# First-layer weights and the distance embedding as one full-width transfer each, with new orders, in a vision transformer on eight cores

### What is the reference?

```python
h = tokens + pos_embed
# attention 1, x = layernorm(h)
q, k, v = (jnp.einsum('bse,hed->bhsd', x, w) for w in (w_q, w_k, w_v))
logits = jnp.einsum('bhqd,bhkd->bhqk', q, k) * d ** (-0.5)
emb_sum = rel_emb[..., 0].sum(axis=-1)          # 199 distances a head
logits = logits + emb_sum[:, clip(k - q, -99, 99) + 99]
h = h + jnp.einsum('bhsd,hde->bse', softmax(logits) @ v, w_o)
# attention 2, x = layernorm(h): qkv of 12 heads, layernorm of q and k, softmax, gates, projection
h = h + o @ proj_w + proj_b
```

### What was edited?

The host lays each first-layer weight out as 128 rows of 1152: the first 768 columns are rows 0 to 127, the last 384 columns hold rows 128 to 191, the left half of their columns in partitions 0 to 63 and the right half in partitions 64 to 127. One transfer brings a weight, and each weight has its own place in `qk2`. The low rows are copied in halves, so that there are twice as many instructions of half the width. The 199 distances are laid out as 112 and 87 rows beside each other and come in one transfer instead of three. All five lists have a new order; of them only the stretches of the first 40 us are shown here, while the rest exchanges neighbours over the whole kernel.

```diff
--- before.py
+++ after.py
 PE_WORK = """
-tok:0.0 tok:1.0 x1t:0.0 warm_up2:0.0 turn_rel:0.0 tok:2.0 tok:3.0 x1t:1.0 x1t:2.0 warm_up3:0.0 x1t:3.0 v1:0.0
+tok:0.0 tok:1.0 x1t:0.0 warm_up2:0.0 turn_rel:0.0 tok:2.0 tok:3.0 x1t:1.0 x1t:2.0 x1t:3.0 warm_up3:0.0 v1:0.0
...
 DVE_WORK = """
-positions:0.0 new_h:0.0 normalise1:0.0 new_h:1.0 sum_distances:0.0 split_lo1:0.0 sum_distances:0.1
-normalise1:1.0 extend_distances:0.0 w1_low:0.0 new_h:2.0 new_h:3.0 split_lo1:1.0 normalise1:2.0 normalise1:3.0
-w1_low:0.1 split_lo1:2.0 split_lo1:3.0 v_copy:0.0 w1_low:0.2 v_copy:0.1 head_means:0.0 maxes:a0.0 maxes:a0.1
+positions:0.0 new_h:0.0 normalise1:0.0 new_h:1.0 split_lo1:0.0 sum_distances:0.0 sum_distances:0.1
+normalise1:1.0 w1_low:0.0 extend_distances:0.0 new_h:2.0 new_h:3.0 split_lo1:1.0 normalise1:2.0 normalise1:3.0
+w1_low:0.1 split_lo1:2.0 scale_affine:0.0 split_lo1:3.0 v_copy:0.0 w1_low:0.2 v_copy:0.1 head_means:0.0
+maxes:a0.0 maxes:a0.1 maxes:a0.2 maxes:a0.3 recip:a0.0 head_means:0.1 recip:a0.1 recip:a0.2 maxes:a0.4 new_h:4.0
...
 SP_WORK = """
-first_pos:0.0 load_x:0.0 first_tok:0.0 store_positions:0.0 load_x:1.0 first_rel:0.0 load_x:2.0 first_wv:0.0
-move_h:0.0 load_x:3.0 move_h:1.0 load_positions:2.0 load_positions:3.0 first_wq:0.0 first_wk:0.0
-write_distances:0.0 load_w2:0.0 read_distances:0.0 load_w2:0.1 load_wo:0.0 load_x:4.0 load_biases:0.0 load_x:5.0
-load_positions:4.0 load_positions:5.0 move_h:2.0 load_x:6.0 move_h:3.0 move_bias:0.0 load_positions:6.0
...
+first_pos:0.0 first_tok:0.0 load_x:0.0 store_positions:0.0 load_x:1.0 first_rel:0.0 first_wv:0.0 load_x:2.0
+load_x:3.0 load_positions:3.0 load_positions:2.0 move_h:1.0 move_h:0.0 first_wq:0.0 move_h:2.0 load_biases:0.0
+first_wk:0.0 write_distances:0.0 load_w2:0.0 read_distances:0.0 load_w2:0.1 load_x:4.0 move_h:3.0
+load_positions:4.0 load_wo:0.0 load_positions:5.0 load_x:5.0 load_x:6.0 move_bias:0.0 load_positions:6.0
...
-STAGED_AT = [slice(n * AH * AD, (n + 1) * AH * AD) for n in (2, 3, 0)]
-REL_AT = slice(AH * AD, 2 * AH * AD)
+W1_STAGED = AH * AD + AH * AD // 2
 W2_ORDER = [1, 0]
 BIAS_ROW, ONES_ROW = 64, 96
 W2_ROWS = (128, BIAS_ROW + 1)
 W2_HALF = [slice(0, W2_W // 2), slice(W2_W // 2, W2_W)]
-REL_1 = 2 * MAX_DIST - 1 - 128
-REL_PARTS = [(0, 0, 128), (1, 0, 64), (1, 64, REL_1)]
+REL_ROWS = (112, 2 * MAX_DIST - 1 - 112)
 
 
 SKEWED = 16
@@ -610,10 +608,10 @@
 
 
         stage_a = qk2[:, 0:2, :].rearrange("p t e -> p (t e)")
-        stage_c = values[:, 0:4 * V_W]
+        stage1 = [qk2[:, :, :].rearrange("p t e -> p (t e)")[:, n * W1_STAGED:(n + 1) * W1_STAGED] for n in range(3)]
         stage2 = (stage_a[:, 0:W2_W], late[:, 0:W2_W])
         setup_mean = h1b[2][:, 0:2 * 2 * FH].rearrange("p (n h) -> p n h", n=2)
-        rel_rows = [st[:, REL_AT].rearrange("p (h d) -> p h d", h=AH) for st in (stage_a, stage_c)]
+        rel_rows = [values[:, n * AH * AD:(n + 1) * AH * AD].rearrange("p (h d) -> p h d", h=AH) for n in range(2)]
         rel_sum = h1b[3][:, 0:2 * AH].rearrange("p (n h) -> p n h", n=2)
         rel_rep = h1b[3][:, 64:64 + 2 * COPIED * AH].rearrange("p (n c h) -> p n c h", n=2, c=COPIED)
         ext = probt[0][0:COPIED * AH, :, :].rearrange("p t k -> p (t k)")[:, 0:ext_w]
@@ -717,12 +715,17 @@
             eng.tensor_tensor(w2[2 * i + 1][rows, cols], stage2[i][rows, cols], w2[2 * i][rows, cols].bitcast(F32),
                               ALU.subtract).then_inc(s_w2lo[i], 1)
 
+        def w1_half(k, half):
+
+            at = (2 * k + half) * (AH // 2) * AD
+            return slice(at, at + AH // 2 * AD)
+
         def w1_pairs(k, tile, staged):
 
             if k == 2:
                 return [(tile, staged)]
-            chunks = tile.rearrange("e (g c r) -> e g c r", g=GROUPS, c=IN_GROUP)
-            heads = staged.rearrange("e (g h d) -> e g h d", g=GROUPS, h=IN_GROUP + 1)
+            chunks = tile.rearrange("e (g c r) -> e g c r", c=IN_GROUP, r=AD + THIRD)
+            heads = staged.rearrange("e (g h d) -> e g h d", h=IN_GROUP + 1, d=AD)
             return [(chunks[:, :, :, 0:AD], heads[:, :, 0:IN_GROUP, :]),
                     (chunks[:, :, :, AD:], heads[:, :, IN_GROUP, :].rearrange("e g (c r) -> e g c r", c=IN_GROUP))]
 
@@ -823,15 +826,11 @@
 
             def load_rel():
 
-                for i, a, b in REL_PARTS:
-                    sp.dma_start(rel_rows[i][a:b, :, :].rearrange("r h d -> r (h d)"),
-                                 rel_emb[128 * i + a:128 * i + b, :]).then_inc(s_rel, 16)
+                sp.dma_start(values[0:REL_ROWS[0], 0:2 * AH * AD], rel_emb).then_inc(s_rel, 16)
 
             def load_w1(n):
 
-                k, w = ((2, w_v), (0, w_q), (1, w_k))[n]
-                for dst, a, b in ((stage_a, 0, 128), (stage_c, 128, DIM)):
-                    sp.dma_start(dst[0:b - a, STAGED_AT[k]], w[a:b, :]).then_inc(s_stage1[n], 16)
+                sp.dma_start(stage1[n], (w_v, w_q, w_k)[n]).then_inc(s_stage1[n], 16)
 
             def load_w2(i, a, b):
 
@@ -981,11 +980,9 @@
 
                 pe.wait_ge(s_rel_sum, 2)
                 m = COPIED * AH
-                nc.tensor.transpose(bank_s[0][0:m, 0:128], rel_rep[:, 0, :, :].rearrange("p c h -> p (c h)"),
-                                    ident[:, 0:128]).then_inc(s_rel_t, 1)
-                nc.tensor.transpose(bank_s[1][0:m, 0:REL_1],
-                                    rel_rep[0:REL_1, 1, :, :].rearrange("p c h -> p (c h)"),
-                                    ident[0:REL_1, 0:REL_1]).then_inc(s_rel_t, 1)
+                for i, n in enumerate(REL_ROWS):
+                    nc.tensor.transpose(bank_s[i][0:m, 0:n], rel_rep[0:n, i, :, :].rearrange("p c h -> p (c h)"),
+                                        ident[0:n, 0:n]).then_inc(s_rel_t, 1)
 
             def embed(bank, t):
 
@@ -1225,11 +1222,15 @@
 
                 k = W1_ORDER[n]
                 cols = slice(k * AH * AD, (k + 1) * AH * AD)
-                act.wait_ge(s_stage1[n], 2 * 16)
-                for tile, at, st, rows in ((w1[0], 0, stage_a, 128), (w1[2], 0, stage_c, 64), (w1[2], 64, stage_c, 64)):
-
-                    for to, staged in w1_pairs(k, tile[at:at + rows, cols], st[0:rows, STAGED_AT[k]]):
-                        ins = nc.scalar.activation(to, staged, ACT.Copy, scale=W1_SCALE[k])
+                act.wait_ge(s_stage1[n], 16)
+                for to, staged in w1_pairs(k, w1[0][:, cols], stage1[n][:, 0:AH * AD]):
+                    ins = nc.scalar.activation(to, staged, ACT.Copy, scale=W1_SCALE[k])
+                ins.then_inc(s_w1hi, 1)
+                for at in (0, 64):
+                    for half in range(2):
+                        for to, staged in w1_pairs(k, w1[2][at:at + 64, w1_half(k, half)],
+                                                   stage1[n][64 * half:64 * half + 64, AH * AD:]):
+                            ins = nc.scalar.activation(to, staged, ACT.Copy, scale=W1_SCALE[k])
                     ins.then_inc(s_w1hi, 1)
 
             def w2_high(n, half):
@@ -1408,8 +1409,8 @@
 
             def sum_distances(n):
 
-                dve.wait_ge(s_rel, len(REL_PARTS) * 16)
-                rows = slice(0, REL_1 if n else 128)
+                dve.wait_ge(s_rel, 16)
+                rows = slice(0, REL_ROWS[n])
                 step(nc.vector.reduce_sum(rel_sum[rows, n, :], rel_rows[n][rows, :, :], AX.X))
                 ready()
                 nc.vector.tensor_copy(rel_rep[rows, n, :, :], rel_sum[rows, n, :].unsqueeze(1)
@@ -1420,8 +1421,9 @@
                 first = SEQ - 1 - (MAX_DIST - 1)
                 dve.wait_ge(s_rel_t, 2)
                 ready()
-                step(nc.vector.tensor_copy(ext[:, first:first + 128], bank_s[0][0:COPIED * AH, 0:128]))
-                step(nc.vector.tensor_copy(ext[:, first + 128:first + 128 + REL_1], bank_s[1][0:COPIED * AH, 0:REL_1]))
+                for i, n in enumerate(REL_ROWS):
+                    at = first + i * REL_ROWS[0]
+                    step(nc.vector.tensor_copy(ext[:, at:at + n], bank_s[i][0:COPIED * AH, 0:n]))
                 ready()
                 step(nc.vector.tensor_scalar(ext[:, 0:first], ext[:, 0:first], ext[:, first:first + 1], None, ALU.add))
                 e = first + 2 * MAX_DIST - 1
@@ -1432,14 +1434,18 @@
             def w1_low(n):
                 k = W1_ORDER[n]
                 cols = slice(k * AH * AD, (k + 1) * AH * AD)
-                for i, st in enumerate((stage_a, stage_c)):
-                    dve.wait_ge(s_w1hi, 3 * n + i + 1)
-                    rows = slice(0, 128 if i == 0 else 64)
-                    for (lo, staged), (hi, _) in zip(
-                            w1_pairs(k, w1[2 * i + 1][rows, cols], st[rows, STAGED_AT[k]]),
-                            w1_pairs(k, w1[2 * i][rows, cols].bitcast(F32), st[rows, STAGED_AT[k]])):
-                        ins = nc.vector.scalar_tensor_tensor(out=lo, in0=staged, scalar=W1_SCALE[k], in1=hi,
-                                                             op0=ALU.mult, op1=ALU.subtract)
```

(128 more changed lines are left out.)

227 lines of the change are left out of this document (70 added, 157 removed).

### What does the profiler show before the change?

The page is one execution under the profiler, slowest core; times in us unless marked ns, Lnnn a source line. Parts: engine busy times, 40 slices in busy tenths (PEclk is TensorE's granted clock), DMA queues, the critical chain, the costliest instruction groups (busy, mean ns, idle before and its releaser), DMA issues.

```text
span 510.3 us, 11356 instructions; the slowest of 8 cores (505.0 to 510.3 us)
## 1 busy us (share of the span) xinstructions
PE 498.2 (98%) x3511; PEld 442.4 (87%) x3511; DVE 344.3 (67%) x1220; ACT 392.8 (77%) x1320; POOL 228.7 (45%) x243
## 2 busy tenths in 40 slices
...
## 3 DMA queue, kind: packets, MB, share of 16 engines
...
## 4 chain that ended last, share of the span: by engine, by line
PE 91%; ACT 2%; DMA 2%; DVE 2%; issue 1%; POOL 1%; SPq 0%; DVEq 0%; ACTq 0%
PE bank_q L1015 19%; PE bank_t L1161 11%; PE bank_c L1183 9%; PE bank_q L1090 9%; PE bank_s L1139 8%; PE bank_s L1150 8%; PE bank_c L1195 6%; PE bank_q L994 5%; PE bank_q L1109 5%; PE bank_q L1103 5%; PE bank_q L1026 4%; PE bank_s L976 1%; DMA xrun<-in_x 1%; PE bank_q L1001 1%; ACT prob L1308 1%
## 5 line engine op out<-in xcount | busy, mean ns | idle before, releaser
L709 POOL TENSOR_TENSOR prob<-prob,by_row 99x394 f32<-99x394 f32 x148 | 130.5, 887 | 186.0 <-DVE by_row L1663 101.7
L1308 ACT ACTIVATE prob<-bank_s,by_row 99x197 f32<-99x197 f32 x192 | 79.4, 429 | 16.1 <-DVE by_row L1649 14.7
L1318 ACT ACTIVATE probt<-bank_t 99x396 f32<-99x396 f32 x160 | 76.4, 505 | 18.0 <-PE bank_t L1161 14.4
L1161 PEld LDWEIGHTS bank_t<-ident,prob 99*99 99x99 f32 x640 | 71.5, 166 | 10.6 <-issue 5.8
L1161 PE MATMUL bank_t<-ident,prob 99*99 99x99 f32 x640 | 78.9, 254 | 0.7 <-ACT probt L1318 0.4
L1649 DVE TENSOR_REDUCE by_row<-bank_s 99x2 f32<-99x394 f32 x96 | 51.4, 564 | 22.5 <-PE bank_s L1150 22.2
L1782 POOL TENSOR_TENSOR ss<-ss,eps_pow 128x12 f32<-128x12 f32 (+2 forms) x26 | 58.9, 2272 | 11.4 <-DVE ss L1559 11.1
L1641 DVE CUSTOM_DVE_ANT_0 prob<-bank_s,dist 99x197 f32<-99x197 f32 x128 | 41.1, 361 | 32.1 <-PE bank_s L1139 21.7
L1308 ACT ACTIVATE prob<-prob,by_row 99x197 f32<-99x197 f32 x128 | 57.3, 454 | 2.1 <-DVE by_row L1641 1.7
L1183 PE MATMUL bank_c<-probt,values 99*96 99x197 f32 (+1 forms) x256 | 50.4, 331 | 0.7 <-ACT ctx L1337 0.7
L1296 ACT ACTIVATE turned_qk<-bank_q,aff 128x197 f32<-128x197 f32 x96 | 44.2, 519 | 7.4 <-PE bank_q L1103 5.6
...
## 6 DMA issues: line engine op xcount, KB each, us to landing
xrun<-in_x SPq DMA_DIRECT2D x13, 384.0 KB, 4.4
...
```

The lines of the kernel that those rows point to most:

```text
L709: eng.tensor_tensor(pr, pr, rec[n % 4][:, :].unsqueeze(2).to_broadcast([ROWS, TILES, SEQ]), ALU.mult).then_inc(s_prob, 1)
L1161: ins = nc.tensor.transpose(bank_t[n % BANKS_T][0:ROWS, kt_ * COLS + r * ROWS:kt_ * COLS + (r + 1) * ROWS], prob[n % 4][:, r, TILE_AT[kt_] ...
L1308: ins = nc.scalar.activation(prob[n % 4][:, r, 0:SEQ], a, ACT.Exp, bias=negmax[n % 4][:, r:r + 1], scale=-1.0 if head.att else 1.0, accum_ ...
L1318: nc.scalar.activation(probt[n % PROBTS][:, :, :].rearrange("p a n -> p (a n)"), bank_t[n % BANKS_T][0:ROWS, 0:2 * COLS], ACT.Copy).then_i ...
```

### How fast was the old version?

| what | value |
|---|---|
| median of three runs | 511.41 us |
| lowest run | 510.51 us |
| profiled execution, own time | 512.11 us |
| its span, slowest core | 510.3 us |
| spans of the eight cores | 505.0 to 510.3 us |
| TensorE busy | 498.2 us (98%) |
| ScalarE busy | 392.8 us (77%) |
| VectorE busy | 344.3 us (67%) |
| GpSimd busy | 228.7 us (45%) |

### What was predicted before the run?

TensorE was taken to bound the kernel, busy 443.3 of 448 us from 62 to 510 us. Minus 0.7 and plus 1.0 gave about plus 0.3 us on 511.4; predicted 511.6 us, between 508.8 and 515.0.

### Faster or slower?

The kernel needs nearly the same time, 0.40% more.

The changed kernel takes 512.74 us, the median of 11 runs, against 510.76 us for the one before: a ratio of 1.0040, with a 95% interval of 1.0022 to 1.0059. It is slower by about 2 us, less than 2%, and more than the measurement is uncertain. The few executions of 540 us and more, in which one die was granted a lower clock, stand in the medians but not in the ratios. Its profiled execution took 512.70 us with a span of 510.9 us (core 7); the other cores ended between 503.8 and 510.8 us.

A forecast was written before the change was run, and what follows sets the result against it.

The forecast's parts named there:

- the head: Before about 42 us: minus 0.7 for a hidden wait, plus 1.0 for a later value copy, about plus 0.3 us.
- the long stretch: From 62 to 510 us: no TensorE work added or removed, so unchanged, give or take a microsecond.
- the weight's arrival: In the head: the third weight's transfer starts near 26 us, takes 7.5 us to landing, arrives near 33.5.
- the term of 1 us for the delay of the value copy: In the head: ScalarE's first value copy, for which TensorE waited 0.43 us at 36.01, comes about 1 us later.
- The low rows: ScalarE in the head: 1.89 us in four instructions; eight of half the width estimated to take 0.6 us more.
- Fewer transfers: At SyncE: save issue time of about 0.4 us each, which TensorE doesn't wait for.
- The wait for `xh`: In the head at 33.92 us: the fourth run is turned ahead of the warm-up, hiding 0.67 us.
- The start of the first values: In the head: first value projection waits behind the 3.90 us warm-up begun at 28.25; nothing starts that sooner.
- The stall on the late distance table: At the first scores: they stall on the late-written distance table and the key weights for 4 us, giving 515.5 us.

### Why the prediction held in sum and missed in several of its terms

**The sum.** I had forecast 511.6 us, between 508.8 and 515.0, and a change well within 2%; measured were 512.74 us. The forecast rise was a few tenths, the measured one 2.0 us against the 11 runs of the kernel before beside it, and 1.5 us against 26 later ones. Two large terms missed with opposite signs: the head was held to cost 0.3 us, and its stage from the first value projection to the first score cost 3.1; the long stretch behind it was put at nothing and gave 1.9 us back. That the sum came so near is in good part luck.

**Main cause: the third weight is issued late, and longer copies stand behind it.** The third weight (`w_k`) is issued at 23.97 us behind a store and two bias loads, instead of by 21.20, lands at 33.2, and the first value copy stands behind its copies in ScalarE's list. TensorE waits 0.9 to 4.0 us for that value copy, 2.5 us in the mean of the cores, and the stage from the first values to the first score takes 12.1 us instead of 9.05. With the weight issued right behind `w_q`, and nothing else altered, the stage took 8.9 us and the kernel 510.5 us. The new orders with their late issue, put into the old layout, cost less: TensorE waited up to 3.6 us, 1.4 us in the mean, the stage took 10.3 us, and the kernel took 511.7 us, which the kernel before can't be told apart from. So the late issue explains the loss only together with the new layout: issuing the weight early takes back 2.2 us, putting back the layout 1.0 us. The other cure, the value copy ahead of the third weight in ScalarE's list, was not tried.

**The arrival was right by two errors, and its price was wrong.** I had put the weight's arrival near 33.5 us, as issued near 26 and 7.5 us under way, and it landed at 33.2 on the slowest core. But it was issued at 23.97, as the third run's rows were ready 2 us sooner than on the core I had read, and took 9.2 us: the 7.5 were those of 384 KB, and one transfer now brings 576. On the eight cores ScalarE began on it between 27.8 and 33.5 us, at 31.5 in the mean. The failed step is the term of 1 us for the delay of the value copy. By its own figures it was 1.4: arrival 0.8 us after ScalarE had been ready, and 0.6 for the low rows. And it was held against the profiled core of the kernel before, where the first value projection began at 32.12 us and ScalarE turned to the weight at 32.73. That was the latest of the eight cores; their mean for the first values was 29.7 us. Part of its lateness was the clock: its unread warm-up matmuls took 3.90 us, at a granted clock of 0.60, and on three of the eight cores the same ones took 2.4 us at 1.00. A transfer that comes at a given time costs more on a core that was ready for it sooner.

**The sum had no term for the clock.** Behind the 3.9 us gap on core 7 the granted clock was 0.57 in the mean of 37 to 41 us, near the lower of its two levels (1.2 of 2.4 GHz), and matmuls of 0.34 us took 0.52. From the first q/k projection to the first score the six cores that had waited 2.0 to 4.0 us needed 5.0 to 5.6 us; the two that had waited 0.9 and 1.0 us needed 4.3, as the kernel before does. When the gap was filled with unread matmuls the clock stayed at 1.00. This agrees with the Trainium skill, "TensorE: Matmul & The Clock Gate", section "What's actually happening", which has the array at 1.2 GHz after idleness and at 2.4 GHz after sustained work. The kernel with the filled gap took 512.9 us all the same: the filling took 3.7 us on every core, about as long as the longest gaps.

**The low rows were sized right on ScalarE and left out on VectorE.** I had estimated 0.6 us more for eight half-width instructions than for the 1.89 us of four; they took 2.48 us. With the layout alone in the old orders TensorE waited 0.8 to 0.9 us for the value copy on every core, the stage took 10.0 us instead of 9.05, and the kernel took 512.9 us, as much as the whole change. VectorE makes the low parts of these rows in twice as many instructions as well, for which the sum had no term: TensorE's wait for its `xn`, ahead of the first values, rose from 2.3 to 2.5 us in every kernel with the new layout. In the changed kernel ScalarE's 0.6 us lies inside the longer wait. With `w_k` early it no longer shows in the stage, because ScalarE began the copies at 28.4 us on the slowest core and had time to spare; what the layout costs that kernel in all isn't shown, since the early issue was not run in the old layout. The Trainium skill, "ScalarE: Activation LUTs", section "What ACT_TABLE_LOAD costs", gives 186 ns an instruction beside its elements, of which 93 overlap back to back. By that page, as an estimate, four more instructions would cost 0.37 us. The trace shows 0.59 us, and the trace decides.

**Fewer transfers bought nothing TensorE could use.** That was forecast, and no run shows otherwise. The weight as one transfer landed 9.2 us after its issue; in the old layout with the same orders ScalarE began on it 8.65 us after the first of its two was issued, on the core that waited longest. The Trainium skill, "DMA: Bandwidth & Descriptors", section "Rules for kernel authors", advises one 128-partition transfer in place of two to separate halves of the partitions, because these share the same engines. Here the two went to 128 and to 64 partitions; the traces show no gain from joining them, nor a loss that can be read out of the scatter.

**The long stretch was not unchanged.** I had taken what follows 62 us as the same within 1 us. From the first score to the end the cores need 466.9 us instead of 468.8, in the mean. Both kernels with the old orders show 468.8 us, all four with the new ones 466.8 to 467.5, in either layout: in these executions, one of each kernel, the new orders give back 1.3 to 2.0 us there. Which of the exchanges does it was not tried. This gain hid most of what the head lost.

**The wait for `xh` went and paid little.** That wait of 0.7 us, 0.4 to 0.7 on the eight cores, was to go when the fourth run is turned ahead of the warm-up. In the changed kernel no core has it. But with the third weight early, where nothing else holds TensorE, it waits 0.4 to 0.7 us for VectorE's value copy a little later, and the stage is only 0.2 us shorter than in the kernel before (8.9 against 9.05). So the term of minus 0.7 was too large.

**The other steps.** The start of the first values, held to be unmoved, is 29.8 us after 29.7. The stall on the late distance table, my strongest way to slower, didn't come: between 20 and 60 us no core of the changed kernel shows a wait of VectorE for it.
